# Feed-forward stage of a pre-norm transformer layer: product of gate and up kept whole on chip, one down projection

## The chip, the cores and the metric

The kernel runs on the eight cores of one Trainium2 chip. All cores run one program, which branches on the parity of the core's number. Each pair of cores takes one of the four sequences. The time is the device time of the slowest core, in microseconds (us). The engines of a core are PE (matmul), DVE (vector), ACT (scalar), POOL (GpSimd) and SP (sync); in this kernel POOL issues all loads of weights and SP all other transfers.

## What is computed

One layer, for X of 4 x 2048 tokens of width 2048:

```
x = x + attn(layernorm(x))        # 16 heads, causal, biases, output projection
h = layernorm(x)
gate = silu((wq_gate - 128) * s_gate[:, None] applied to h)     # 2048 -> 5632
up   =      (wq_up   - 128) * s_up[:, None]   applied to h      # 2048 -> 5632
x = x + (wq_down - 128) * s_down[:, None] applied to (gate * up)  # 5632 -> 2048
```

The three weights of the feed-forward part come as int32 of 0 to 255. A load casts them to bf16, and DVE subtracts 128. The scales of gate and up are per row of the hidden width, those of down per output column.

## The kernel before, in words

Even cores own tokens 0 to 1151 of a sequence (nine tiles of 128), odd cores tokens 1152 to 2047 (seven tiles), so that odd cores, whose queries see more keys, have less of the rest. `ROLES[0]` and the map `first` belong to the even cores, `ROLES[1]` and the map `last` to the odd ones. The field `first` of a role, a number, is 0 for even cores and 9 for odd cores; `if r.first` is therefore true on odd cores.

The order of work on each engine is written out by hand, one function for each engine, with semaphores between them. After attention comes the output projection (L875, `pe_o`), in four blocks of 512 output columns. DVE adds its sums to the residual `xa`, which stays in SBUF in f32. In the last block DVE normalises each tile, PE transposes it (L736) and ACT copies it out of PSUM into `at` (L660). The last tile's transposes stand between the first and the second block of gate (`pe_share`).

The feed-forward stage is then cut in groups of the hidden width (44 tiles of 128): odd cores in four groups of 12, 10, 12 and 10 tiles, even cores in six of 8, 8, 8, 8, 6 and 6. In a group, PE runs for each pair of hidden tiles one pass of gate and one of up (`pe_gu`, L900): 16 matmuls each for two rows of weights and each block of tokens, 448 wide on odd cores (two blocks), 384 on even cores (three). On an odd core a pass is 64 matmuls. ACT writes silu of the gate sums (L727), DVE multiplies them with the up sums (L578) into the tiles `a` of this group. Gate uses two PSUM banks and up two more. Then the down projection of the group runs (`pe_d`, L913): for each of the 4 x 7 (or 4 x 9) output tiles a sum over the group's tiles, in four banks. DVE adds it to `xa` (L589), and the next group adds again. In the last group SP stores each tile (L357).

Weights of gate and up are in three buffers of 1 MB (`load_gu`, L386): the load for pass i waits until pass i-3 is done. DVE subtracts 128 (L553). The down weights have four buffers, one for each 512 output columns (`load_wd`, L391). A group's weights are loaded while the group before is in its down projection. DVE subtracts 128 (L560) and multiplies by the down scale (L564) while PE is in gate and up.

## Time and profile before

| | |
|---|---|
| median of 3 runs | 1784.36 us (1779.95, 1784.36, 2121.18) |
| profiled execution, core 5 | span 1780.8 us |
| odd cores 1, 3, 5, 7 | 1777.7, 1775.6, 1780.8, 1776.8 us |
| even cores 0, 2, 4, 6 | 1760.8, 1763.3, 1759.7, 1757.6 us |
| mean granted clock of the cores | 0.993 to 0.998 of full speed |
| PE, DVE, ACT, POOL busy on core 5 | 96%, 46%, 23%, 5% |

The span is from the first to the last instruction of one core in one execution; no device time is given for that execution itself, but the span lies within the two lower runs. A busy share is that of the whole span. The gate and up of core 5 start at 974.3 us; the last down projection starts at 1716.8 us. In the rows below, a number in square brackets at the end of a row of the timeline is how long the engine was idle before it, and what released it.

### The profile page before, as it was taken

Reading aid. Unit: us, or ns where it says so; the run is one execution under the profiler, and the core shown is the slowest. Engines: PE = TensorE matmul, PEld = TensorE weight load, DVE = VectorE, ACT = ScalarE, POOL = GpSimd, SP = SyncE. Lnnn points to the kernel's source line nnn. Section 1 sums busy time; section 2 is a strip of 40 time slices with the busy share of each in tenths; the row PEclk is TensorE's granted clock in tenths of the full one; section 3 lists DMA queues with packets and bytes.
Section 4 is the critical chain, followed back from the end, with each engine's and each line's share of the span. In section 5 each row is a group of like instructions: output and inputs, shape, how many; then the busy total and the mean of one; then the engine's idle time right before and its main releaser. Section 6 shows DMA issues by size and latency. Waiting matters only on the chain.

```text
span 1780.8 us, 25081 instructions; the slowest of 8 cores (1757.6 to 1780.8 us)
## 1 busy us (share of the span) xinstructions
PE 1718.1 (96%) x9840; PEld 883.7 (50%) x9840; DVE 814.3 (46%) x1035; ACT 416.5 (23%) x577; POOL 95.3 (5%) x122
## 2 busy tenths in 40 slices
PE   3999999999999999999798999999999999999999
PEld 1545555555555555555344555445554555445544
...
GB/s 227 205 66 64 25 25 24 25 72 24 14 23 60 25 25 24 51 46 89 179 146 119 72 91 78 57 78 104 91 72 93 120 95 79 52 78 111 85 44 122
DMA packets 27529, 137.09 MB, mean 77 GB/s; under 512 B 3600, under 2 KB 3600, under 8 KB 17168
## 3 DMA queue, kind: packets, MB, share of 16 engines
...
## 4 chain that ended last, share of the span: by engine, by line
PE 90%; DVE 3%; issue 3%; DMA 2%; ACT 1%; DVEq 0%; POOL 0%; ACTq 0%; SPq 0%; POOLq 0%
PE PS L900 30%; PE PS L782 28%; PE PS L913 15%; PE PS L858 4%; PE PS L824 4%; PE PS L841 4%; PE PS L875 3%; DVE SM L500 2%; DMA AR<-wvp 1%; DMA AR<-x 1%; PE PS L736 1%; ACT AR L681 1%; PE PS L799 1%; ACT AR L660 0%; PE PS L826 0%
## 5 line engine op out<-in xcount | busy, mean ns | idle before, releaser
L782 PE MATMUL PS<-AR 128*128 128x512 bf16 (+1 forms) x2560 | 577.9, 375 | 7.6 <-ACT AR L660 7.6
L900 PE MATMUL PS<-AR 128*128 128x448 bf16 x2816 | 534.8, 353 | 0.8 <-ACT AR L727 0.8
L900 PEld LDWEIGHTS PS<-AR 128*128 128x128 bf16 x2816 | 275.7, 98 | 258.8 <-issue 2.5
L782 PEld LDWEIGHTS PS<-AR 128*128 128x128 bf16 x2560 | 242.0, 98 | 255.4 <-issue 12.1
L913 PE MATMUL PS<-AR 128*128 128x512 bf16 x1232 | 266.6, 379 | 1.3 <-DVE AR L578 1.3
L681 ACT ACTIVATE AR<-PS,SM 128x2048 bf16<-128x2048 f32 (+6 forms) x112 | 184.5, 1648 | 313.0 <-DVE SM L500 313.0
L500 DVE TENSOR_REDUCE SM<-PS 128x1 f32<-128x2048 f32 (+6 forms) x112 | 211.6, 1890 | 91.5 <-PE PS L826 88.0
L727 ACT ACTIVATE AR<-PS,SGP 128x448 f32<-128x448 f32 x88 | 55.7, 634 | 666.1 <-PE PS L900 666.1
L528 DVE COPY AR<-PS 128x1024 bf16<-128x1024 bf16 x224 | 132.1, 590 | 160.8 <-PE PS L841 160.2
L913 PEld LDWEIGHTS PS<-AR 128*128 128x128 bf16 x1232 | 120.5, 98 | 146.7 <-issue 1.7
L578 DVE SCALAR_TENSOR_TENSOR AR<-PS,SUP,AR 128x448 bf16<-128x448 f32 x88 | 60.2, 684 | 273.3 <-PE PS L900 273.3
L589 DVE TENSOR_TENSOR AR<-AR,PS 128x512 f32<-128x512 f32 x112 | 77.0, 688 | 222.9 <-PE PS L913 222.9
L841 PEld LDWEIGHTS PS<-IDT,AR 128*128 128x128 bf16 x1456 | 100.1, 98 | 63.1 <-issue 15.9
L841 PE MATMUL PS<-IDT,AR 128*128 128x128 bf16 x1456 | 118.6, 220 | 11.9 <-DVE AR L528 11.8
L824 PE MATMUL PS<-AR 128*128 128x512 bf16 (+3 forms) x400 | 97.7, 362 | 6.7 <-ACT AR L681 5.0
L858 PE MATMUL PS<-AR 128*128 128x512 bf16 (+1 forms) x448 | 84.8, 341 | 0.3
L512 DVE TENSOR_SCALAR AR<-AR,SM 128x2048 bf16<-128x2048 bf16 (+6 forms) x112 | 78.1, 697 | 12.0
L875 PE MATMUL PS<-AR 128*128 128x512 bf16 x350 | 76.4, 379 | 1.1 <-ACT AR L689 1.1
L553 DVE TENSOR_SCALAR AR<-AR 128x4096 bf16<-128x4096 bf16 x44 | 54.5, 1240 | 44.6 <-DMA AR<-wgp 34.0
L858 PEld LDWEIGHTS PS<-AR 128*128 128x128 bf16 x448 | 42.7, 98 | 37.5 <-issue 1.8
L674 ACT ACTIVATE AR<-PS 128x512 bf16<-128x512 f32 x64 | 38.1, 595 | 78.4 <-PE PS L782 78.4
L736 PE MATMUL PS<-IDT,AR 128*128 128x128 bf16 x368 | 26.6, 228 | 29.6 <-DVE AR L493 19.9
...
## 6 DMA issues: line engine op xcount, KB each, us to landing
...
AR<-wdp POOLq DMA_DIRECT2D x8, 1536.0 KB, 10.0
...
```

Source lines behind the costliest of these rows:

```text
L500: v.reduce_max(neg_max(k, i), psf[:, c0:c0 + r.width(j)], axis=AX.X, negate=True).then_inc(s_mx, 1)
L512: v.tensor_scalar_mul(p, p, row_rcp(k, i)).then_inc(s_sc, 1)
L528: v.tensor_copy(dst, src).then_inc(p_ev, 1)
L589: v.tensor_tensor(x_sl, x_sl, bank(4 + n % 4), ALU.add).then_inc(d_ev, 1)
L681: a.activation(m.pb[k % 2][:, c0:c0 + w], psf[:, c0:c0 + w], AF.Exp, bias=neg_max(k, i), scale=1.0, accum_out=row_sum(k, i)).then_inc(s_ex, 1)
L782: mm = t.matmul(out, lhs, rhs, start=(c == 0), stop=(c == NCH - 1))
L824: t.matmul(psf[:, a0:a1], q, m.kb[h % 2][:, a0 - c0:a1 - c0], start=True, stop=a1 < c1)
L841: mm = t.transpose(bank16(4)[:, col * 128:(col + 1) * 128], m.pb[k % 2][:, c0 + kt * 128:c0 + (kt + 1) * 128], IDT.ap())
L858: mm = t.matmul(bank(5)[:, q0:gw], m.vt[h // 4 % 2][:, v0:v0 + 128], m.pt[g][:, kt * gw + q0:(kt + 1) * gw], start=(kt == 0), stop=(kt == ...
L875: mm = t.matmul(bank(o_bank(n)), m.at[:, c0:c0 + 128], m.wo[dm][:, c * 512:(c + 1) * 512], start=(c == c1), stop=(c == NCH - 1))
L900: mm = t.matmul(bank(2 * up + p % 2)[:, 0:r.qw], w[:, w0:w0 + 128], m.at[:, c0:c0 + r.qw], start=(c == 0), stop=(c == NCH - 1))
L913: mm = t.matmul(bank(4 + n % 4), m.a[k][:, tt * 128:(tt + 1) * 128], m.wd[dm][:, k * 512:(k + 1) * 512], start=(k == 0), stop=(k == nk - 1))
```

## The change

- The product `a` of gate and up is kept for all 44 hidden tiles. It takes the room of the residual. So each tile of the residual is stored to a tensor `x1` in HBM (SP, once the last block of the output projection is added), and 512-column pieces of it are loaded again for the down projection, in six or seven buffers `xs`.
- There is one stage of gate and up (44 passes) and then one down projection, each output tile a sum over 44 hidden tiles. The first eight output tiles (seven on odd cores) run part by part: all of them over part 0 of the weights, then over part 1, then part 2; the others run tile by tile.
- The down weights are no longer multiplied by the scale. DVE multiplies each sum by the scale in PSUM and then adds it to the residual piece.
- Gate and up weights have two buffers in place of three, each loaded by two transfers of 512 KB. Blocks of tokens are 288 wide on even cores (four), 448 on odd cores as before. The eight PSUM banks rotate.
- The down weights of each 512 output columns are in three parts, in two sets of buffers. On odd cores part 0 of the first set is loaded ahead of the third pass's weights; parts 1 and 2 when gate and up are done.
- Two gate blocks stand before the last transposes in place of one.

The diff, without the imports of the semaphores, the even cores' map and the host's packing of the weights:

```diff
-         gt=[0, 8, 16, 24, 32, 38, 44]),
+         ni=2, hw=288, dparts=[0, 12, 28, 44]),
...
-         gt=[0, 12, 22, 34, 44]),
+         ni=1, hw=448, dparts=[0, 16, 30, 44]),
...
+            ws=[Weights(raw=b16(146944, 8192)),
+                Weights(raw=b16(98304, 8192))],
+            gh=[f32(78848, 7168)],
+            a=[b16(57344 + t * 1792, 1792) for t in range(12)] + [b16(t * 1792, 1792) for t in range(32)],
+            wd=[[b16(193024, 16384), b16(164352, 14336), b16(178688, 14336)],
+                [b16(119296, 16384), b16(135680, 14336), b16(150016, 14336)]],
+            sd=[f32(78848 + i * 2048, 2048) for i in range(2)],
+            xs=[f32(82944 + i * 2048, 2048) for i in range(7)])
...
+        def muls(r, s, q):
+            return r.nq * (s // 2) + q + 1
...
+            for tt in range(r.no):
+                s.wait_ge(o_ev, 4 * r.no + tt + 1)
+                s.dma_start(out=x1_d.ap()[tt * 128:(tt + 1) * 128, :],
+                            in_=m.xa[:, tt * 2048:(tt + 1) * 2048]).then_inc(x1s, 16)
+            nd, nx = 4 * r.no, len(m.xs)
+            s.wait_ge(x1s, 16 * r.no)
+            s.wait_ge(a_mu, r.nq * NSL)
+            load_sd(s, m, 0)
+            load_sd(s, m, 1)
+            for n in range(nx):
+                load_x1(s, r, m, n)
             for n in range(nd):
                 dm, tt = n // r.no, n % r.no
-                s.wait_ge(d_ev, (r.ngrp - 1) * nd + n + 1)
-                c0 = tt * 2048 + dm * 512
+                s.wait_ge(d_ev, n + 1)
                 s.dma_start(out=y_out.ap()[tt * 128:(tt + 1) * 128, dm * 512:(dm + 1) * 512],
-                            in_=m.xa[:, c0:c0 + 512]).then_inc(yst, 16)
-            s.wait_ge(yst, 16 * nd)
+                            in_=m.xs[n % nx]).then_inc(yst[n % nx], 16)
+                if n >= 2 and n - 2 + nx < nd:
+                    s.wait_ge(yst[(n - 2) % nx], 16 * ((n - 2) // nx + 1))
+                    load_x1(s, r, m, n - 2 + nx)
+                if tt == r.no - 1 and dm < 2:
+                    load_sd(s, m, dm + 2)
...
+        def load_wa(g, m, s):
+            c0 = s // 2 * 4096
+            w_in = wg_in if s % 2 == 0 else wu_in
+            g.dma_start(out=m.ws[s % 2].raw[:, 0:2048], in_=w_in.ap()[:, c0:c0 + 2048]).then_inc(wal[s % 2], 16)
+        def load_wb(g, m, s):
+            c0 = s // 2 * 4096 + 2048
+            w_in = wg_in if s % 2 == 0 else wu_in
+            g.dma_start(out=m.ws[s % 2].raw[:, 2048:4096], in_=w_in.ap()[:, c0:c0 + 2048]).then_inc(wbl[s % 2], 16)
+        def load_wd(g, r, m, dm, p):
+            k0, k1 = r.dparts[p], r.dparts[p + 1]
+            c0 = (dm * NHT + k0) * 512
+            g.dma_start(out=m.wd[dm % 2][p], in_=wd_in.ap()[:, c0:c0 + (k1 - k0) * 512]).then_inc(
+                wdl[3 * (dm % 2) + p], 16)
...
-            load_gu(g, r, m, 0)
-            if r.first:
-                load_gu(g, r, m, 2)
+            load_wa(g, m, 0)
+            load_wb(g, m, 0)
             g.wait_ge(c_bob, 16)
             add_bo(g, r, m, 1)
             g.wait_ge(s_mm, r.nslot)
             load_wo(g, m, 2)
             load_wo(g, m, 3)
             if r.first:
-                load_gu(g, r, m, 1)
+                load_wa(g, m, 1)
+                load_wb(g, m, 1)
             g.wait_ge(o_ev, r.no)
             for dm in (0, 2, 3):
                 add_bo(g, r, m, dm)
-            g.wait_ge(o_mm, 2 * r.no)
+            g.wait_ge(o_mm, 4 * r.no)
+            if r.first:
+                g.wait_ge(bo_ad, 4)
+                load_wd(g, r, m, 0, 0)
+            else:
+                load_wa(g, m, 1)
+                load_wb(g, m, 1)
+            for s in range(2, 2 * NSL):
+                if s % 2:
+                    g.wait_ge(u_mm, muls(r, s - 2, r.nq - 1))
+                else:
+                    g.wait_ge(g_mm, muls(r, s - 2, r.nq - 1))
+                load_wa(g, m, s)
+                load_wb(g, m, s)
+            if not r.first:
+                g.wait_ge(g_mm, r.nq * NSL)
+                load_wd(g, r, m, 0, 0)
+            g.wait_ge(u_mm, r.nq * NSL)
             load_wd(g, r, m, 0, 1)
-            g.wait_ge(o_mm, 4 * r.no)
-            if not r.first:
-                load_gu(g, r, m, 1)
-            load_wd(g, r, m, 0, 0)
             load_wd(g, r, m, 0, 2)
-            g.wait_ge(bo_ad, 4)
-            load_sd(g, m)
-            g.wait_ge(o_mm, 5 * r.no)
-            if not r.first:
-                load_gu(g, r, m, 2)
-            load_wd(g, r, m, 0, 3)
-            for grp in range(r.ngrp):
-                for i in range(2 * r.gs[grp] + 3, 2 * r.gs[grp + 1] + 3):
-                    if i < 2 * NSL:
-                        load_gu(g, r, m, i)
-                if grp + 1 < r.ngrp:
-                    for dm in range(4):
-                        g.wait_ge(d_mm, 4 * r.no * grp + r.no * (dm + 1))
-                        load_wd(g, r, m, grp + 1, dm)
+            for p in range(3):
+                load_wd(g, r, m, 1, p)
+            for dm in range(2, 4):
+                g.wait_ge(d_mm, r.no * (dm - 1))
+                for p in range(3):
+                    load_wd(g, r, m, dm, p)
...
+        def dve_shift_plain(v, m, s):
+            w = m.ws[s % 2].raw
+            v.wait_ge(wal[s % 2], 16 * (s // 2 + 1))
+            v.wait_ge(wbl[s % 2], 16 * (s // 2 + 1))
+            v.tensor_scalar_add(w, w, -128.0).then_inc(wp_cv, 1)
+        def dve_a_plain(v, r, m, s, q):
+            i, half, row = r.plain[q]
+            t = s // 2 * 2 + row
+            v.wait_ge(u_mm, muls(r, s, q))
+            v.wait_ge(g_ev, muls(r, s, q))
+            if t >= 12:
+                v.wait_ge(x1s, 16 * r.no)
+            c0 = (2 * i + half) * r.hw
+            v.scalar_tensor_tensor(m.a[t][:, c0:c0 + r.hw], bank(plain_bank(r, s, q))[:, 0:r.hw],
+                                   SUP.ap()[:, t:t + 1], quad(r, m.gh[i], row, half),
+                                   ALU.mult, ALU.mult).then_inc(a_mu, 1)
+        def dve_shift_wd(v, r, m, dm, p):
+            w = m.wd[dm % 2][p]
+            v.wait_ge(wdl[3 * (dm % 2) + p], 16 * (dm // 2 + 1))
+            v.tensor_scalar_add(w, w, -128.0).then_inc(wd_cv, 1)
+        def dve_d(v, r, m, n):
+            dm = n // r.no
+            ps = bank(d_bank(r, n))
+            x = m.xs[n % len(m.xs)]
+            v.wait_ge(d_mm, n + 1)
+            v.wait_ge(sdl[dm % 2], 16 * (dm // 2 + 1))
+            v.tensor_tensor(ps, ps, m.sd[dm % 2], ALU.mult).then_inc(d_sc, 1)
+            v.wait_ge(d_sc, n + 1)
+            v.wait_ge(xsl[n % len(m.xs)], 16 * (n // len(m.xs) + 1))
+            v.tensor_tensor(x, x, ps, ALU.add).then_inc(d_ev, 1)
...
+            dve_shift_plain(v, m, 1)
+            v.wait_ge(c_su, 16)
+            for s in range(0, 2 * NSL, 2):
+                if s:
+                    dve_shift_plain(v, m, s + 1)
+                for q in range(r.nq):
+                    if q == 1 and s + 2 < 2 * NSL:
+                        dve_shift_plain(v, m, s + 2)
+                    dve_a_plain(v, r, m, s + 1, q)
+            dve_shift_wd(v, r, m, 0, 0)
+            dve_shift_wd(v, r, m, 0, 1)
+            dve_shift_wd(v, r, m, 0, 2)
+            for n in range(4 * r.no):
+                dve_d(v, r, m, n)
+                dm, tt = n // r.no, n % r.no
+                if dm < 3 and tt in (1, 3, 5):
+                    dve_shift_wd(v, r, m, dm + 1, tt // 2)
...
+        def plain_bank(r, s, q):
+            return (0, 1, 2, 3, 6, 7, 4, 5)[(r.nq * s + q) % 8]
+        def d_bank(r, n):
+            return plain_bank(r, 2 * NSL, n)
...
+        def pe_plain(t, r, m, s, q):
+            i, half, row = r.plain[q]
+            if q == 0:
+                t.wait_ge(wp_cv, s + 1)
+            if s == 0:
+                tiles = -(-(2 * i + half + 1) * r.hw // 128)
+                t.wait_ge(ln_ev, 2 * (r.nt + tiles))
+                if q == 2:
+                    t.wait_ge(o_ev, 5 * r.no)
+            pe_bank_wait(t, r, s, q)
+            c0 = (2 * i + half) * r.hw
+            for c in range(NCH):
+                b = ((0, 2), (3, 1))[row][c // 8]
+                w = wblock(m, s, b)[:, c % 8 * 128:(c % 8 + 1) * 128]
+                h0 = c * r.own + c0
+                mm = t.matmul(bank(plain_bank(r, s, q))[:, 0:r.hw], w, m.at[:, h0:h0 + r.hw],
+                              start=(c == 0), stop=(c == NCH - 1))
+            mm.then_inc(u_mm if s % 2 else g_mm, 1)
+        def pe_bank_wait(t, r, s, q):
+            j = r.nq * s + q - 8
+            if j >= 0:
+                if j // r.nq % 2:
+                    t.wait_ge(a_mu, muls(r, j // r.nq, j % r.nq))
+                else:
+                    t.wait_ge(g_ev, muls(r, j // r.nq, j % r.nq))
...
+        def pe_d_part(t, r, m, n, p):
+            dm, tt = n // r.no, n % r.no
+            t.wait_ge(wd_cv, 3 * dm + p + 1)
+            if dm == 0 and p == 2:
+                t.wait_ge(a_mu, r.nq * NSL)
+            if p == 0:
+                if n < 8:
+                    pe_bank_wait(t, r, 2 * NSL, n)
+                else:
+                    t.wait_ge(d_ev, n - 7)
+            k0, k1 = r.dparts[p], r.dparts[p + 1]
+            for k in range(k0, k1):
+                mm = t.matmul(bank(d_bank(r, n)), m.a[k][:, tt * 128:(tt + 1) * 128],
+                              m.wd[dm % 2][p][:, (k - k0) * 512:(k - k0 + 1) * 512], start=(k == 0), stop=(k == NHT - 1))
+            if p == 2:
+                mm.then_inc(d_mm, 1)
...
-            pe_gu(t, r, m, 0, 0)
+            pe_plain(t, r, m, 0, 0)
+            pe_plain(t, r, m, 0, 1)
             pe_transpose_tile(t, m, r.nt + r.no - 1)
-            for p in range(1, 2 * r.qp):
-                pe_gu(t, r, m, 0, p)
-            for grp in range(r.ngrp):
-                for i in range(2 * r.gs[grp] + 1, 2 * r.gs[grp + 1] + 1):
-                    if i < 2 * NSL:
-                        for p in range(2 * r.qp):
-                            pe_gu(t, r, m, i, p)
-                t.wait_ge(a_mu, 2 * r.qp * r.gs[grp + 1])
-                for n in range(4 * r.no):
-                    pe_d(t, r, m, grp, n)
+            for q in range(2, r.nq):
+                pe_plain(t, r, m, 0, q)
+            for s in range(1, 2 * NSL):
+                for q in range(r.nq):
+                    pe_plain(t, r, m, s, q)
+            early = min(8, r.no)
+            for p in range(3):
+                for n in range(early):
+                    pe_d_part(t, r, m, n, p)
+            for n in range(early, 4 * r.no):
+                for p in range(3):
+                    pe_d_part(t, r, m, n, p)
```

**The instructions of PE on an odd core**, from the last tiles' transposes on. L736 and L789 are the transposes, L900 and L954 gate and up, L913 and L979 down. Before:

```order
L736 MATMUL PS<-IDT,AR 128x128 x32
L900 MATMUL PS<-AR 128x448 x16
L736 MATMUL PS<-IDT,AR 128x128 x16
L900 MATMUL PS<-AR 128x448 x816
L913 MATMUL PS<-AR 128x512 x336
L900 MATMUL PS<-AR 128x448 x640
L913 MATMUL PS<-AR 128x512 x280
L900 MATMUL PS<-AR 128x448 x768
L913 MATMUL PS<-AR 128x512 x336
L900 MATMUL PS<-AR 128x448 x576
L913 MATMUL PS<-AR 128x512 x280
```

And now:

```order
L789 MATMUL PS<-IDT,AR 128x128 x32
L954 MATMUL PS<-AR 128x448 x32
L789 MATMUL PS<-IDT,AR 128x128 x16
L954 MATMUL PS<-AR 128x448 x2784
L979 MATMUL PS<-AR 128x512 x1232
```

One block of 16 moved ahead of the last transposes, and the four down pieces became one at the end.

**The instructions of DVE on an odd core** around the beginning of the last down projection. L553 and L613 subtract 128 from gate and up weights, L578 and L623 are the products, L589, L638 and L641 treat the down sums, L630 subtracts 128 from down weights. Before:

```order
L560 TENSOR_SCALAR AR<-AR 128x5120 [waits wd_loaded3]
L564 TENSOR_TENSOR AR<-AR 128x5120 [waits wd_shifted]
L578 SCALAR_TENSOR_TENSOR AR<-PS,SUP,AR 128x448 [waits u_mm,g_ev,d_mm] x4
L589 TENSOR_TENSOR AR<-AR,PS 128x512 [waits d_mm,d_ev] x28
```

And now:

```order
L623 SCALAR_TENSOR_TENSOR AR<-PS,SUP,AR 128x448 [waits u_mm,g_ev,x1_stored] x4
L630 TENSOR_SCALAR AR<-AR 128x8192 [waits wd_loaded0]
L630 TENSOR_SCALAR AR<-AR 128x7168 [waits wd_loaded1]
L630 TENSOR_SCALAR AR<-AR 128x7168 [waits wd_loaded2]
L638 TENSOR_TENSOR PS<-PS,AR 128x512 [waits d_mm,sd_loaded0]
L641 TENSOR_TENSOR AR<-AR,PS 128x512 [waits d_scaled,x1_loaded0]
L638 TENSOR_TENSOR PS<-PS,AR 128x512 [waits d_mm,sd_loaded0]
```

The shift of the down weights' first parts stands behind the last product, and each sum has two operations.

**The instructions of POOL on an odd core** at the end of the output projection (L400 and L454 add the bias of the output projection for seven tiles). Before:

```order
L386 DMA AR<-wup 128x4096
L400 TENSOR_TENSOR AR<-AR 128x7x512 [waits o_ev,res_loaded0]
L400 TENSOR_TENSOR AR<-AR 128x7x512 [waits res_loaded2]
L400 TENSOR_TENSOR AR<-AR 128x7x512 [waits res_loaded3]
L391 DMA AR<-wdp 128x6144 [waits o_mm] x2
```

And now:

```order
L442 DMA AR<-wup 128x2048
L454 TENSOR_TENSOR AR<-AR 128x7x512 [waits o_ev,res_loaded0]
L454 TENSOR_TENSOR AR<-AR 128x7x512 [waits res_loaded2]
L454 TENSOR_TENSOR AR<-AR 128x7x512 [waits res_loaded3]
L447 DMA AR<-wdp 128x8192 [waits o_mm,bo_added]
L437 DMA AR<-wgp 128x2048 [waits g_mm]
L442 DMA AR<-wgp 128x2048
```

One load of a part of 8192 columns stands where four loads of 6144 columns were, and the loads of the third pass follow it.

## Rows read from the trace of the kernel before

**Rows 1.** Spans of the cores: core, us from first to last instruction, mean granted clock.

```profile
core 2: 1763.3 us, clock 0.994
...
core 5: 1780.8 us, clock 0.993
```

**Rows 2.** The page, part 1: busy us, share of the span, instructions.

```profile
PE 1718.1 (96%) x9840; PEld 883.7 (50%) x9840; DVE 814.3 (46%) x1035; ACT 416.5 (23%) x577; POOL 95.3 (5%) x122
```

**Rows 3.** The page, part 4: chain that ended last, shares by line.

```profile
PE PS L900 30%; PE PS L782 28%; PE PS L913 15%; PE PS L858 4%; PE PS L824 4%; PE PS L841 4%; PE PS L875 3%; DVE SM L500 2%; DMA AR<-wvp 1%; DMA AR<-x 1%; PE PS L736 1%; ACT AR L681 1%; PE PS L799 1%; ACT AR L660 0%; PE PS L826 0%
```

**Rows 4.** PE's groups by shape, core 5, then core 4: busy us, mean ns, idle before.

```profile
L900 PE MATMUL PS<-AR 128*128 128x448 bf16 x2816 | 534.8, 353 | 0.8 <-ACT AR L727 0.8
...
L913 PE MATMUL PS<-AR 128*128 128x512 bf16 x1232 | 266.6, 379 | 1.3 <-DVE AR L578 1.3
L841 PE MATMUL PS<-IDT,AR 128*128 128x128 bf16 x1456 | 118.6, 220 | 11.9 <-DVE AR L528 11.8
...
L900 PE MATMUL PS<-AR 128*128 128x384 bf16 x4224 | 688.6, 326 | 1.1 <-ACT AR L727 1.1
```

**Rows 5.** Timeline, one pass: start us, us, engine line op [idle before <-releaser].

```profile
1050.56 0.53 POOL L386 DMA_DIRECT2D AR<-wgp  x1 [11.58 <-PE PS L900]
...
1058.09 1.23 DVE L553 TENSOR_SCALAR AR<-AR 128x4096 bf16<-128x4096 bf16 x1 [0.86 <-DMA AR<-wgp]
...
1062.66 0.53 POOL L386 DMA_DIRECT2D AR<-wup  x1 [11.58 <-PE PS L900]
```

**Rows 6.** Landing of gate loads, 1020 to 1150; of up loads, 1600 to 1690.

```profile
DMA to landing us min/median/max: 7.4/7.8/10.3
...
DMA to landing us min/median/max: 7.6/8.6/14.5
```

**Rows 7.** Four pieces of the V weights, 200 to 380 us: durations, starts; landing.

```profile
L371 POOL DMA_DIRECT2D AR<-wvp x4: 527/541/557, 358.0 to 359.6; - x4
DMA to landing us min/median/max: 5.0/8.0/11.2
```

**Rows 8.** Timeline, last transposes and first blocks of gate, core 5.

```profile
972.57 0.61 PE L736 MATMUL PS<-IDT,AR 128*128 128x128 bf16 x8 [2.58 <-ACT AR L660]
...
974.29 4.29 PE L900 MATMUL PS<-AR 128*128 128x448 bf16 x16
...
979.12 1.94 ACT L660 ACTIVATE AR<-PS 128x1024 bf16<-128x1024 bf16 x2 [3.51 <-PE PS L736]
...
983.27 0.92 PE L900 MATMUL PS<-AR 128*128 128x448 bf16 x4 [0.77 <-ACT AR L727]
```

**Rows 9.** Timeline of DVE: shift and scaling of a down weight.

```profile
1003.50 1.76 DVE L560 TENSOR_SCALAR AR<-AR 128x6144 bf16<-128x6144 bf16 x1
...
1005.36 3.36 DVE L564 TENSOR_TENSOR AR<-AR 128x6144 bf16<-128x6144 bf16 x1
```

**Rows 10.** Timeline, last change from gate/up to down.

```profile
1715.78 0.68 DVE L578 SCALAR_TENSOR_TENSOR AR<-PS,SUP,AR 128x448 bf16<-128x448 f32 x1 [2.34 <-PE PS L900]
...
1716.83 60.59 PE L913 MATMUL PS<-AR 128*128 128x512 bf16 x280 [1.29 <-DVE AR L578]
```

**Rows 11.** Timeline of PE after a long idle; a stretch with mean granted clock (0.83).

```profile
875.21 1.01 PE L841 MATMUL PS<-IDT,AR 128*128 128x128 bf16 x8 [4.34 <-DVE AR L528]
876.01 3.19 PE L799 MATMUL PS<-AR 128*128 128x512 bf16 x7
...
860.00:890.00 30.00, 22.52 (x114) 10.97 (x112) 13.97 (x15) 4.21 (x6) 10.83 (x7) 0.83 0.57 137
```

**Rows 12.** Transfers by kind: KB each, median us from issue to landing.

```profile
AR<-wdp POOLq DMA_DIRECT2D x8, 1536.0 KB, 10.0
...
AR<-wop POOLq DMA_DIRECT2D x4, 2048.0 KB, 13.6
```

**Rows 13.** The end: last sum on the timeline; the stores of the output.

```profile
1777.60 0.69 DVE L589 TENSOR_TENSOR AR<-AR,PS 128x512 f32<-128x512 f32 x1 [1.47 <-PE PS L913]
...
y<-AR SPq DMA_DIRECT2D x28, 256.0 KB, 2.2
```

203 lines of the change are left out of this document (63 added, 140 removed).

## The prediction

> **What bounds the kernel now.** First the spans of the cores [rows 1]: the slowest is core 5, an odd core (896 tokens); the slowest even core (1152 tokens) is 17.5 us shorter. The time is that of the slowest core, so the odd cores decide, and the even ones have 17.5 us to spare. Then the busy shares of core 5 [rows 2]: PE 96%, every other engine under half. Then the chain of waits [rows 3]: 30% of the span is PE on L900 (gate and up) and 15% on L913 (down), the two lines that change, and the largest share that is not PE's is 3% for DVE. Then the groups by shape [rows 4]: 448 columns take 534.8 us / 2816 = 189.9 ns each, 512 columns 266.6 / 1232 = 216.4 ns, on the even core 384 columns 688.6 / 4224 = 163.0 ns. At 2.4 GHz the columns alone are 186.7, 213.3 and 160 ns, so about 3 ns lie over them. The same rows give the waits before these groups: 0.8 us for ACT and 1.3 us for DVE in the whole feed-forward stage of core 5. **There are 2.1 us of waiting to win, no more.** The change can give PE fewer waits than that, or new ones.
>
> One thing in the code decides who loads what: `if r.first` tests a number, 0 for even and 9 for odd cores. So the odd cores, not those whose map is called `first`, load the first up weights and part 0 of the down weights ahead; the order of POOL's instructions shows it.
>
> **What the change costs an odd core, part by part.**
>
> *Matmuls.* 2816 of 448 columns and 1232 of 512, before and after. Term 0.
>
> *Weight buffers, three to two.* A pass is 64 matmuls; 1062.66 - 1050.56 = 12.10 us lie between two issues on POOL [rows 5]. A load had two passes to land. Now the load for pass s+2 starts when pass s ends, and must be landed and shifted (1.23 us) when pass s+1 ends: 12.10 - 1.23 - 0.15 for the hand-overs leaves 10.7 us. In the stretch 1020 to 1150 us the 1 MB gate loads took 7.4 to 10.3 us, median 7.8 [rows 6]. Each load is now issued as two of 512 KB. The nearest rows are the four 512 KB pieces of the V weights, issued back to back from 358.0 to 359.6: landing 5.0 (I take it for the first) to 11.2 us (the last) after their own issue [rows 7]. The last thus lands at 12.8 us after the first issue, 2.6 us for each piece after the first, and two pieces land at 7.6 us, as one of 1 MB does. Bounds per pass: 0, or 12.8 - 10.7 = 2.1 us if two pieces took as long as four. I take 0, since 7.6 and even 10.3 are under 10.7. While DVE waits for such a load, three products queue behind it; PE comes back to their banks only 24 us later, since eight banks now rotate. Nobody waits.
>
> *Start of the stage.* Before, one block of 16 matmuls ran, then the last transposes, and the next block covered ACT's copies (979.12, 1.94 us for two); PE lost 0.77 us before it went on at 983.27 [rows 8]. Now both first blocks run ahead of the transposes, which move by one block (16 x 189.9 ns = 3.04 us) with ACT's copies: 979.12 + 3.04 + 1.94 = 984.10, and PE some 0.3 us later, 984.4. Term +1.1. Bounds: 0, or +2.2 if the half clock that this place shows (4.29 us for a block against 3.04 and the last one's tail of 0.15) comes a second time.
>
> *Between gate/up and down.* Five changes of stage go and one stays. None had a wait but the 1.3 us above, so nothing comes back. The scaling of the down weights leaves DVE (3.36 us each [rows 9]), and two operations per output tile come for one; DVE was behind no one there, and with 1.5 us in 9.5 (44 x 216.4 ns) per tile it is still not. Term 0, covered by PE's own matmuls; without that cover it would be 28 x 0.8 us.
>
> *Start of down.* Before, weights were ready and PE waited 1.29 us for the last product: it began 1715.78, took 0.68, PE went on at 1716.83, 0.37 behind its end [rows 10]. Now DVE shifts part 0 (128x8192) behind that product. A shift of 4096 columns takes 1.23 us, of 6144 columns 1.76 [rows 5, 9]; another 2048 make 2.29. With starts overlapping by 0.1, it ends at 1716.36 + 2.29 = 1718.65, PE goes on at 1719.02: 3.5 us in place of 1.3. Term +2.2. Bounds +1.1 (as a 4096 shift) and +3.3 (as the 3.36 us operation).
>
> *Clock.* Where PE had idled 4.34 us, seven matmuls of 512 columns took 3.19 us, against 7 x 216.4 ns and a tail of 0.16, 1.67; the mean granted clock of 860 to 890 us is 0.83 [rows 11], so part of it went at 1.2 GHz. After 2.58 us of idling a block took 4.29 instead of 3.19 us [rows 8]. The 3.5 us gap lies between them. I take the second price, 1.1, with half the difference to the first, 0.4: +1.5. Bounds 0 and 2.8, both prices.
>
> *Feeding down.* Part 0 lasts 7 tiles x 16 x 216.4 ns = 24.2 us. Parts 1 and 2 (1.75 MB each) are issued when gate/up ends; 2 MB take 13.6 us, 1.5 MB 10.0 [rows 12], against 7.8 for 1 MB, so about 5.6 us per further MB. Part 1 lands after 12 us, part 2 after 22, the next quarter (5.5 MB) after 53; they are wanted at 28, 49 and 70 us. Price 0. The residual goes out through SP while PE runs the fourth block of the output projection and the first pass; it comes back under the 66 us of the first quarter.
>
> *The end.* Before: one sum of 0.69 us at 1777.60 and stores of 2.2 us [rows 13]. Now a scaling comes ahead of the sum, by a semaphore; two chained operations of DVE start 0.10 us after each other's end (1003.50 + 1.76 and 1005.36 [rows 9]). Term 0.69 + 0.10 = +0.8.
>
> **Sum:** 0 + 1.1 + 0 + 2.2 + 1.5 + 0 + 0.8 = **+5.6 us**, for core 5 a span of 1786.4. Even core: 5632 matmuls of 288 columns. From 448 to 384 columns the price falls by 26.9 ns, 0.42 per column, so 163.0 - 96 x 0.42 = 122.7 ns: 691.0 us for 688.6, +2.4. Its stage start gains 1.1 (eight banks and more blocks behind the transposes), down starts 1.8 later (a 6144 shift), clock and end as above: +5.4, at most 1763.3 + 5.4 = 1768.7. It stays behind. The profiled span, 1780.8, is 0.9 us over the lowest run and 3.6 under the median of the runs, 1784.36, so I add the sum to the median: **1790 us**.
>
> **Rivals.**
>
> *Loads too late (slower).* With two buffers each of 42 passes waits as soon as a load lands after 10.7 us. For: one took 10.3, and one 14.5 with down loads ahead of it [rows 6]. Against: medians of 7.8 and 8.6, and down loads are not in front of them any more. At a landing of 11.5 us it costs 42 x 0.8 = 34 us, 1824 with the rest: from there on it is over 2%. At 12.8 it is 42 x 2.1 = 88 us, 1878. Chance 5%, and 8% for a milder form, ten passes late by 1 us, 1800.
>
> *Narrow blocks too dear (slower, even cores).* From 122.7 + 17.7 / 5632, 126 ns, an even core is the slowest. The price is at least 163.0 x 0.75 = 122.3 ns. The nearest rows below 384 columns are the transposes of 128: 118.6 us / 1456 = 81.5 ns in the mean [rows 4], 28 over their columns; as such 288 columns would take 148 ns, 142 us more in all, 1911. Against: eight transposes in a row took 0.61 us, latency and all [rows 8]; the mean holds the latency of many short rows. Chance 2%. A rule of the Trainium skill speaks for this rival: TensorE: Matmul & The Clock Gate, section Back-to-back issue gap, gives a stream of weight load and matmul about 81 ns at 128 columns and 131 at 512. By an estimate on that line 288 columns cost 102 and 384 cost 114 ns, and the even core pays 5632 x 102 - 4224 x 114 ns = 93 us. The trace does not bear the rule out: its 384 and 512 columns take 163.0 and 216.4 ns [rows 4].
>
> *Down weights starve PE (slower).* Each quarter's loads would have to come 14 us after they are wanted, three times: +42, 1832. Nothing in [rows 12] is near. Chance 2%.
>
> *Nothing new shows (same).* Only the scaling at the end is seen: +0.8, 1785. Chance 16%.
>
> *Faster by over 2%.* Needs 36 us where PE waits for 2.1: 1%.
>
> **How the numbers follow.** The forecast, +2 to +10 us, has 66%. 2% (36 us) is about what a measurement of this kernel can tell from no change. Runs lie some 4 us apart. The range goes from nothing new on a low run, 1781, to the milder late loads on a high one, 1806; 10% lie outside with the strong rivals and the last case, and some scatter. Faster 0.01, same 0.90, slower 0.09.
>
> **What the new profile would show.** Right: on an odd core 2816 matmuls at 190 ns with no wait between passes, gate/up loads landing near 8 us, one wait of the down line for the shift of 3 to 4 us and slow matmuls behind it; on even cores 123 ns per matmul. Wrong: PE waiting for the shift in every pass; 288 columns at 126 ns or more, with an even core the slowest; waits in the down line for parts 1 and 2. Each of these would carry the time over the range.

## The result, and the profile after

The changed kernel takes 1791.76 us (median of 21 runs), the kernel before 1783.98 us (21 runs on the same chip). The ratio is 1.0038, 95% interval 1.0028 to 1.0048. So it is slower by 6.8 us, which is real, and far under 2%. The forecast was 1790 us, with +5.6 us as its sum. The first profiled execution of the changed kernel was disturbed, as other executions of either kernel now and then are, so its profile is taken from another execution (the first experiment), and disturbed ones are left out of all comparisons.

Below are cores of that execution: the core, its span, its mean granted clock. They answer to [rows 1].

```profile
core 2: 1766.4 us, clock 0.994
core 3: 1790.8 us, clock 0.993
core 4: 1766.7 us, clock 0.994
core 5: 1785.2 us, clock 0.995
```

An odd core is still the slowest, and the even ones are 24 us behind. Next the busy times and the chain of waits of core 3, from its page, as in [rows 2, 3]:

```profile
PE 1721.7 (96%) x9840; PEld 885.6 (49%) x9840; DVE 725.5 (41%) x959; ACT 416.7 (23%) x577; POOL 111.3 (6%) x161
...
PE PS L954 29%; PE PS L835 28%; PE PS L979 15%; PE PS L911 4%; PE PS L877 4%; PE PS L894 4%; PE PS L934 3%; DVE SM L559 2%; DMA AR<-wvp 1%; PE PS L789 1%; ACT AR L735 1%; PE PS L852 1%; DMA AR<-wup 1%; DMA AR<-x 0%; ACT AR L714 0%
```

DVE works 89 us less than before (814.3 us in [rows 2]), and POOL issues 161 instructions where it issued 122. Neither shows in the time. The chain is what it was: gate and up (L954, before L900) and down (L979, before L913) are PE's own matmuls. The two groups by shape on core 3 (columns as in [rows 4]) hold most of the loss:

```profile
L954 PE MATMUL PS<-AR 128*128 128x448 bf16 x2816 | 534.0, 353 | 3.0 <-ACT AR L714 1.9 <-DVE AR L613 1.1
...
L979 PE MATMUL PS<-AR 128*128 128x512 bf16 x1232 | 267.4, 380 | 3.4 <-DVE AR L630 3.4
```

And on the even core 2:

```profile
L954 PE MATMUL PS<-AR 128*128 128x288 bf16 x5632 | 691.3, 286 | 0.0
```

PE waited 2.1 us in these groups before [rows 4]. It now waits 6.4 us: 1.9 for ACT's copies, 1.1 for the shift of gate and up weights, 3.4 for the shift of part 0 of the down weights.

**Where the 6.8 us lie.** The whole feed-forward stage, from the first gate matmul to the end of the span, took 806.0, 806.2, 806.5 and 805.3 us on cores 1, 3, 5, 7 before (mean 806.0), and now 812.7, 812.9, 812.0 and 813.2 (mean 812.7): +6.7 us. So the stage holds all of it. The stages before it did not change, yet they scatter by some 5 us from one execution to the next: the stage began at 969.4 to 974.3 us before, and at 973.2 to 977.9 in this execution. One span is therefore no measure of 1 us. The experiments are read by two numbers: the length of this stage in the profiled execution, and the span of an odd core as a mean over all its comparable executions, which has a standard error of 0.4 to 1.2 us in most runs and about 2 us with late loads. The kernel before ran beside the experiments on each of their three chips, and its odd cores took 1777.6, 1778.3 and 1777.2 us there. Of the kernel before, the latter is 1777.6 us (even cores 1760.7). Of the changed kernel it is 1784.2 (even 1765.4): +6.6 and +4.7.

### The profile page after: what moved, and what is told of

Same layout as the page of the kernel before. It is cut to its first block, busy times and chain, and to the rows that moved or that the text cites. A ratio compares the mean times of both kernels' runs of the same rounds, so it can differ in the third digit from the quotient of the medians.

```text
span 6484.9 us, 25037 instructions; the slowest of 8 cores (1765.8 to 6484.9 us)
## 1 busy us (share of the span) xinstructions
PE 6446.3 (99%) x9840; PEld 2103.3 (32%) x9840; DVE 722.7 (11%) x959; ACT 429.6 (7%) x577; POOL 110.9 (2%) x161
## 4 chain that ended last, share of the span: by engine, by line
PE 99%; DMA 0%; DVE 0%; issue 0%; ACT 0%; POOL 0%; DVEq 0%; ACTq 0%; SPq 0%; POOLq 0%
PE PS L835 32%; PE PS L954 31%; PE PS L979 16%; PE PS L877 5%; PE PS L911 5%; PE PS L894 5%; PE PS L934 4%; PE PS L852 1%; PE PS L789 1%; PE PS L879 0%; DMA AR<-wvp 0%; DMA AR<-x 0%; ACT AR L714 0%; DVE AR L587 0%; DVE AR L630 0%
## 5 line engine op out<-in xcount | busy, mean ns | idle before, releaser
L835 PE MATMUL PS<-AR 128*128 128x512 bf16 (+1 forms) x2560 | 2110.9, 1083 | 5.7 <-ACT AR L714 5.7
L954 PE MATMUL PS<-AR 128*128 128x448 bf16 x2816 | 2023.3, 1001 | 1.4 <-ACT AR L714 1.4
L954 PEld LDWEIGHTS PS<-AR 128*128 128x128 bf16 x2816 | 623.6, 221 | 1398.7 <-issue 1398.7
L979 PE MATMUL PS<-AR 128*128 128x512 bf16 x1232 | 1011.5, 1104 | 3.4 <-DVE AR L630 3.4
L835 PEld LDWEIGHTS PS<-AR 128*128 128x128 bf16 x2560 | 558.7, 221 | 1276.2 <-issue 1269.9
L979 PEld LDWEIGHTS PS<-AR 128*128 128x128 bf16 x1232 | 272.7, 221 | 742.0 <-issue 742.0
L894 PEld LDWEIGHTS PS<-IDT,AR 128*128 128x128 bf16 x1456 | 286.2, 221 | 276.9 <-issue 258.1
L894 PE MATMUL PS<-IDT,AR 128*128 128x128 bf16 x1456 | 360.7, 485 | 4.1 <-DVE AR L587 4.1
L877 PE MATMUL PS<-AR 128*128 128x512 bf16 (+3 forms) x400 | 329.9, 1030 | 0.0
L911 PE MATMUL PS<-AR 128*128 128x512 bf16 (+1 forms) x448 | 307.3, 947 | 0.0
L934 PE MATMUL PS<-AR 128*128 128x512 bf16 x350 | 288.5, 1104 | 1.1 <-ACT AR L743 1.1
L623 DVE SCALAR_TENSOR_TENSOR AR<-PS,SUP,AR 128x448 bf16<-128x448 f32 x88 | 60.2, 684 | 1766.6 <-PE PS L954 1766.6
L911 PEld LDWEIGHTS PS<-AR 128*128 128x128 bf16 x448 | 97.5, 220 | 196.6 <-issue 195.2
L934 PEld LDWEIGHTS PS<-AR 128*128 128x128 bf16 x350 | 77.1, 221 | 205.4 <-issue 205.2
L638 DVE TENSOR_TENSOR PS<-PS,AR 128x512 f32<-128x512 f32 x28 | 19.6, 699 | 929.7 <-PE PS L979 929.7
L877 PEld LDWEIGHTS PS<-AR 128*128 128x128 bf16 x400 | 82.4, 215 | 118.8 <-issue 114.2
L789 PE MATMUL PS<-IDT,AR 128*128 128x128 bf16 x368 | 80.9, 481 | 18.8 <-DVE AR L552 16.9
L852 PE MATMUL PS<-AR 128*128 128x512 bf16 x98 | 84.4, 1104 | 0.0
```

The source lines that it names most:

```text
L789: mm = t.transpose(bank16(4 + half)[:, c * 128:(c + 1) * 128], m.pb[i % 2][:, (half * 8 + c) * 128:(half * 8 + c + 1) * 128], IDT.ap())
L835: mm = t.matmul(out, lhs, rhs, start=(c == 0), stop=(c == NCH - 1))
L852: mm = t.matmul(bank(6 + n % 2), m.at[:, c0:c0 + 128], m.wo[0][:, c * 512:(c + 1) * 512], start=(c == 0), stop=(c == OH - 1))
L877: t.matmul(psf[:, a0:a1], q, m.kb[h % 2][:, a0 - c0:a1 - c0], start=True, stop=a1 < c1)
L894: mm = t.transpose(bank16(4)[:, col * 128:(col + 1) * 128], m.pb[k % 2][:, c0 + kt * 128:c0 + (kt + 1) * 128], IDT.ap())
L911: mm = t.matmul(bank(5)[:, q0:gw], m.vt[h // 4 % 2][:, v0:v0 + 128], m.pt[g][:, kt * gw + q0:(kt + 1) * gw], start=(kt == 0), stop=(kt == ...
```

## The experiments

**Theory.** The loss is four small pieces that lie one after another on PE: the copies at the start of the stage, the shift of part 0 at the start of down with the half clock that follows, a few late weight buffers, and the scaling at the end. **Rival A:** the loss is in the weight stream, with two buffers or two DMAs for each load, and is spread over all passes. **Rival B:** it is in the narrow blocks or in the second operation on each output tile.

### The changed kernel again

No edit.

> The changed kernel once more, as it stands, on the chip on which the other three of this call run. Both theories: 5 to 8 us over the kernel before (ratio 1.003 to 1.0045). Its undisturbed profile should show on an odd core a wait of the first gate blocks of 1.8 us for ACT, a wait of the down line of 3.4 us for the shift, a piece of half clock behind it, and 0.9 us more at the end.

The ratio is 1.0030 (1.0016 to 1.0044), the median 1791.39 us. This is the execution whose rows stand above.

### The shift of part 0 one block earlier

DVE shifted part 0 behind the last product. Here it does so ahead of the last product.

```diff
+                    if q == r.nq - 1 and s + 2 == 2 * NSL:
+                        dve_shift_wd(v, r, m, 0, 0)
                     dve_a_plain(v, r, m, s + 1, q)
-            dve_shift_wd(v, r, m, 0, 0)
```

> One edit: DVE shifts part 0 of the down weights ahead of the last product, not behind it. Theory A (the change lost its time at a few places, each as the prediction priced it): part 0 does not need the last product, and the banks that the first tiles want are free, so the down line waits for nothing: the 3.4 us go, and with them the half clock (1.2 us): 4.6 us less than the changed kernel, 1 to 3 us over the kernel before. Theory B (the loss is spread, by more traffic or by the earlier stages being longer, and the wait before down is incidental): 2 us less at most, since something else, a bank or the last product, ends the wait about as late.

First the changed kernel, timeline of core 3 at the start of down, as in [rows 10]:

```profile
1516.10 0.68 DVE L623 SCALAR_TENSOR_TENSOR AR<-PS,SUP,AR 128x448 bf16<-128x448 f32 x1 [2.34 <-PE PS L954]
1516.40 3.80 POOL L447 DMA_DIRECT2D AR<-wdp  x4 [23.16 <-PE PS L954]
1516.70 2.32 DVE L630 TENSOR_SCALAR AR<-AR 128x8192 bf16<-128x8192 bf16 x1
...
1519.28 1.01 PE L979 MATMUL PS<-AR 128*128 128x512 bf16 x2 [3.42 <-DVE AR L630]
```

Then this one:

```profile
1506.47 2.28 DVE L630 TENSOR_SCALAR AR<-AR 128x8192 bf16<-128x8192 bf16 x1
1508.89 0.68 DVE L623 SCALAR_TENSOR_TENSOR AR<-PS,SUP,AR 128x448 bf16<-128x448 f32 x1
...
1509.01 1.24 PE L980 MATMUL PS<-AR 128*128 128x512 bf16 x5 [0.36 <-DVE AR L630]
```

Its group by shape on the same core:

```profile
L980 PE MATMUL PS<-AR 128*128 128x512 bf16 x1232 | 266.1, 379 | 0.4 <-DVE AR L630 0.4
```

The wait falls from 3.42 to 0.36 us, and the same 1232 matmuls take 266.1 us in place of 267.4: the piece at half clock is gone. The stage falls to a mean of 807.35 us (-5.3), and the mean span of an odd core to 1778.6 (-5.6). The ratio is 1.0011 (0.9999 to 1.0023). I had expected -4.6. In the mean of the four odd cores the wait falls by 3.0 us and the busy time of the down group by 1.6 (267.7 to 266.1), which makes 4.6. The other 0.65 us of the stage are waits for late gate and up weights, 0.8 us in the changed kernel's profile and 0.15 in this one. The edit does not touch them, so they are scatter between executions. The start of down is where most of the loss lay.

### The last transposes behind one block

```diff
             pe_plain(t, r, m, 0, 0)
-            pe_plain(t, r, m, 0, 1)
             pe_transpose_tile(t, m, r.nt + r.no - 1)
-            for q in range(2, r.nq):
+            for q in range(1, r.nq):
```

> One edit: only one gate block ahead of the last transposes, as in the kernel before. Theory A: the second block (3.04 us) covers ACT's two copies (0.7 + 1.94 us), and with eight banks no wait for a bank follows: the 1.8 us go, 1.8 us less than the changed kernel. Theory B: 0 to 0.5 us.

Timeline of PE and ACT around the last transposes, changed kernel, core 3, as in [rows 8]:

```profile
977.91 6.93 PE L954 MATMUL PS<-AR 128*128 128x448 bf16 x32
984.68 1.06 PE L789 MATMUL PS<-IDT,AR 128*128 128x128 bf16 x16
...
985.38 1.94 ACT L714 ACTIVATE AR<-PS 128x1024 bf16<-128x1024 bf16 x2 [6.14 <-PE PS L789]
...
987.66 2.62 PE L954 MATMUL PS<-AR 128*128 128x448 bf16 x13 [1.93 <-ACT AR L714]
```

And with one block ahead of them:

```profile
975.80 3.82 PE L954 MATMUL PS<-AR 128*128 128x448 bf16 x16
979.46 1.06 PE L789 MATMUL PS<-IDT,AR 128*128 128x128 bf16 x16
980.35 12.84 PE L954 MATMUL PS<-AR 128*128 128x448 bf16 x67
```

The wait of 1.93 us is gone altogether, since the next block follows the transposes at once and covers ACT. The stage is 3.6 us shorter in the one profile, the mean span of an odd core 3.0 us (18 spans), against an expectation of -1.8. There is no ratio for it; two executions took 1785.4 us in the mean. It is less even than before, where 0.77 us was lost here [rows 8]. Of the 3.6 us, the rows of the four odd cores show 1.8 for this wait, 0.6 for fewer late weight buffers (0.8 to 0.2 us), 0.6 less busy time in the down group (267.7 to 267.1) and 0.4 less in gate and up. The late buffers and the down group are not where the edit is. So 1.8 us is what the edit is shown to give back; the rest is in part scatter.

### Both

Both diffs together.

> Both edits. Theory A: 4.6 + 1.8 = 6.4 us less than the changed kernel, so level with the kernel before or 1 us under it: it has none of the 2.1 us of waits of before, and 0.9 us more at the end. Theory B: 3 to 6 us over the kernel before remain.

The ratio is 1.0001 (0.9986 to 1.0015), the median 1783.73 us; an odd core takes 1777.3 us in the mean, the stage 805.5. All the loss is gone, with two weight buffers, 288-token blocks, split loads and the scaling still in. It is level with the kernel before and does not beat it; no version here does.

### Without the scaling of the sums

The multiplication by the down scale is left out, so the output lacks that factor.

```diff
-            v.tensor_tensor(ps, ps, m.sd[dm % 2], ALU.mult).then_inc(d_sc, 1)
-            v.wait_ge(d_sc, n + 1)
```

> The changed kernel without the multiplication of the down sums by their scale (it is left out, so the output lacks that factor). Theory A: only the last tile's scaling lies on the path, so the time falls by the 0.87 us that lie between the starts of scaling and sum in the profile (the prediction had 0.8); the odd cores' mean falls by 0.9 us from 1784.2. Theory B (VectorE's second operation per tile also holds up its shifts or PE): the down line's busy time falls as well, 2 us or more in all.

The end of the changed kernel on core 3, timeline, as in [rows 13]:

```profile
1786.88 0.70 DVE L638 TENSOR_TENSOR PS<-PS,AR 128x512 f32<-128x512 f32 x1 [7.94 <-PE PS L979]
1787.76 0.69 DVE L641 TENSOR_TENSOR AR<-AR,PS 128x512 f32<-128x512 f32 x1 [0.17 <-DVE PS L638]
```

The scaling and the sum start 0.88 us apart. Without the scaling an odd core takes 1783.3 us, -0.9 (ratio 1.0024, 0.9996 to 1.0051). A difference of 0.9 us is no larger than the standard error of such a difference, and the two ran on different chips, so the 0.88 us of the rows carry this reading. The down group of this run, by shape:

```profile
L977 PE MATMUL PS<-AR 128*128 128x512 bf16 x1232 | 267.8, 381 | 3.5 <-DVE AR L630 3.5
```

It costs PE as much with DVE doing one operation for each output tile as with two. By the rows, what the scaling costs is its last instance, and Rival B has lost its second half.

### Loads one block and two blocks later

A load for pass s+2 waits until pass s is done. Here it waits until one more block (16 matmuls, 3.03 us), or two, of pass s+1 are done. That shortens the time to land from about 12.1 to 9.1 and to 6.1 us, and is how the margin of two buffers is measured.

```diff
-                    g.wait_ge(u_mm, muls(r, s - 2, r.nq - 1))
+                    g.wait_ge(g_mm, muls(r, s - 1, 0))
                 else:
-                    g.wait_ge(g_mm, muls(r, s - 2, r.nq - 1))
+                    g.wait_ge(u_mm, muls(r, s - 1, 0))
```

The second kernel has `muls(r, s - 1, 1)` in both.

> The load for pass s+2 waits until the first block of pass s+1 is done, so it is issued one block later: 3.03 us on odd cores, 1.97 on even ones. It measures the margin of two buffers. By the prediction a load has 10.7 us and takes 7.6, so 3.1 us of margin are just used up: a wait of 0 to 0.3 us in most passes and more in those with a late landing, 5 to 25 us over the changed kernel. If the margin is larger (two pieces land faster than one of 1 MB), no difference; if it is already used up (the waits of 0.6 to 1.1 us seen in the changed kernel are typical), 3 us in each of 42 passes, 127 us more.

> The same, two blocks later: 6.05 us on odd cores, 3.94 on even ones. By the prediction each pass of an odd core lasts 6.05 + 7.6 + 1.23 + 0.15 = 15.0 us in place of 12.1: 42 x 2.9 = 123 us more, 1912 us, with a wait for DVE's shift in every pass; even cores need 12.9 of their 15.8 us and stay as they are. If a landing takes 6.9 us, 94 us more; if it takes 9, 182 us more.

One block later takes 1890.53 us, ratio 1.0574 (1.0498 to 1.065); an odd core is at 1882.3 us, +98, where I had expected 5 to 25. Two blocks later took 2046.46 us in its one run, +260 us for an odd core against an expected 123. Both expectations missed. The waits of PE in core 3 (us in total, times, longest), with one block:

```profile
PE PS L954 <- DVE AR L613: 67.2, 42, 3.6
```

And its group by shape:

```profile
L954 PE MATMUL PS<-AR 128*128 128x448 bf16 x2816 | 558.3, 360 | 69.1 <-DVE AR L613 67.2 <-ACT AR L714 1.8
```

All 42 passes wait, 67.2 to 81.2 us on the four odd cores (mean 73.4, 1.75 a pass), and the group's busy time rises from 534.0 to 558.3 us. The timeline of one pass shows the second part and the row of a stretch under it its clock (the number behind the busy times of the five engines is the mean granted clock):

```profile
1102.43 0.53 POOL L437 DMA_DIRECT2D AR<-wgp  x1 [13.02 <-PE PS L954]
...
1112.00 1.23 DVE L613 TENSOR_SCALAR AR<-AR 128x4096 bf16<-128x4096 bf16 x1 [9.25 <-DMA AR<-wgp]
...
1113.49 13.95 PE L954 MATMUL PS<-AR 128*128 128x448 bf16 x64 [2.51 <-DVE AR L613]
```

```profile
1099.00:1480.00 381.00, 336.01 (x1685) 166.58 (x1683) 64.36 (x79) 33.11 (x52) 27.42 (x52) 0.96 0.42 72
```

The issue is at 1102.43, DVE starts the shift 9.57 us later and PE goes on at 1113.49, 11.06 us after the issue. Its 64 matmuls then take 13.95 us; at full clock they take 64 x 189.6 ns and a tail, 12.3 us. So this wait of 2.51 us costs 4.2. Not every wait has such a price: on the same core the passes behind waits of 2.13 and 2.44 us also took 13.95 us, those behind 2.05 and 2.16 us took 12.27. With two blocks, the waits and the stretch:

```profile
PE PS L954 <- DVE AR L613: 173.0, 42, 6.5
```

```profile
1099.00:1480.00 381.00, 296.63 (x1340) 140.53 (x1339) 52.84 (x65) 25.40 (x40) 22.13 (x42) 0.87 0.33 58
```

The waits are 173.0 to 176.8 us; the remaining 85 us go with a granted clock of 0.87. The changed kernel in the same stretch has:

```profile
1099.00:1480.00 381.00, 379.93 (x2009) 196.19 (x2007) 79.42 (x95) 40.31 (x64) 32.68 (x62) 1.00 0.49 86
```

What follows: a load needs 9.1 us and 1.75 of waiting, so 10.9 us from the end of a pass to PE's next matmul in the mean, and two buffers give 12.1. The mean margin in this run is 1.2 us, where the prediction had 3.1. Rival A is therefore near, and yet not what happened: in its profile an odd core of the changed kernel waits for one or two of its 42 passes.

### Narrower blocks on odd cores

```diff
-         ni=1, hw=448, dparts=[0, 16, 30, 44]),
+         ni=2, hw=224, dparts=[0, 16, 30, 44]),
...
-            gh=[f32(78848, 7168)],
+            gh=[f32(78848 + i * 3584, 3584) for i in range(2)],
```

The buffer of the gate sums becomes two of half the size; nothing else changes.

> Odd cores with four blocks of 224 tokens in place of two of 448: 5632 matmuls of 224 columns, as even cores have 5632 of 288. It measures the price of narrower blocks on the cores that decide. By the row slope (columns at 2.4 GHz and some 3 ns) a matmul takes 96.4 ns, 5632 x 96.4 = 542.9 against 534.1 us: 8 to 9 us more than the changed kernel, less up to 1.8 us that smaller first blocks save at the start. If a matmul cannot be shorter than its weight load of 98 ns, 552 us and 18 us more. By the rule of the Trainium skill (TensorE: Matmul & The Clock Gate, section Back-to-back issue gap), 93 ns by an estimate on the line between its two figures, 10 us less than by the slope.

Groups by shape of core 3:

```profile
L954 PE MATMUL PS<-AR 128*128 128x224 bf16 x5632 | 540.4, 259 | 1.1 <-ACT AR L779 0.8 <-DVE AR L613 0.3
L979 PE MATMUL PS<-AR 128*128 128x512 bf16 x1232 | 266.1, 379 | 3.2 <-DVE AR L630 3.2
```

224 columns take 540.4 / 5632 = 96.0 ns, which is the slope of [rows 4] carried on (122.7 - 64 x 0.42 = 95.8), and the two halves cost 192.0 ns where one block of 448 costs 189.6. Twice the matmuls cost 6.4 us of busy time. An odd core takes 1787.3 us, +3.1 (ratio 1.0049, 1.0023 to 1.0076), where 8 to 9 less up to 1.8 were expected; that missed. Part of the difference has rows: the start of the stage waits less (0.8 us on core 3 and nothing on the others, in place of 1.8), and after the wait of 3.2 us the down group shows no half clock on three of the four odd cores (266.1 us; 267.8 on core 7). Rival B loses its first half, since 288 columns on the even cores lie on the same line.

### One transfer for each load

The load of 1 MB is one transfer of 4096 columns and not two of 2048, once on the kernel with loads one block later and once on the kernel with both repairs.

```diff
-            g.dma_start(out=m.ws[s % 2].raw[:, 0:2048], in_=w_in.ap()[:, c0:c0 + 2048]).then_inc(wal[s % 2], 16)
+            g.dma_start(out=m.ws[s % 2].raw, in_=w_in.ap()[:, c0:c0 + 4096]).then_inc(wal[s % 2], 16)
...
-                load_wb(g, m, s)
...
-            v.wait_ge(wbl[s % 2], 16 * (s // 2 + 1))
```

> The kernel with the load one block later, but each load as one transfer of 1 MB in place of two of 512 KB. There every pass of an odd core waited, 1.6 to 1.9 us, so a change of the landing shows 42 times. The prediction took two pieces to land when one of 1 MB does. If so, the waits stay within 0.3 us per pass of those (70 to 80 us in all) and the odd cores at 1882 us within 12. If the split costs a landing its second issue of 0.5 us, 21 us less wait and some half clocks fewer, 1850 us. If the split helps, more than 1895.

> Both edits (shift of part 0 ahead of the last product, one block ahead of the last transposes), and each load as one transfer. Two buffers leave some passes with a late landing (0.2 to 1.1 us of wait for the shift on each odd core). If one transfer lands like two, 1777 us in the mean of the odd cores as with both edits alone, within 1 us; if it lands 0.5 us earlier, those waits go, 0.5 to 1 us less.

With late loads, where every pass waits, an odd core goes from 1882.3 to 1869.7 us (8 spans of the second), -12.6; the ratio to the kernel before is 1.0556 (1.0535 to 1.0577). PE's waits on core 3, before the first comma in total:

```profile
PE PS L949 <- DVE AR L608: 65.7, 42, 3.3
```

Over the four odd cores the waits fall from a mean of 73.4 to 66.0 us and the busy time of the group from 562.4 to 556.2. That is 0.3 us for each of 42 passes, 0.18 of it as waiting. It falls between the two forecasts (1882 within 12, and 1850). The two kernels ran on different chips, and single cores overlap: they wait 67.2 to 81.2 us with two transfers and 61.6 to 71.7 with one. So two transfers of 512 KB may cost a little, where the prediction took them to be equal; it is not shown. With both repairs it is 1.0004 (0.9993 to 1.0014), 1777.9 us for an odd core against 1777.3. No odd core waits for a shift in gate and up there; with two transfers they wait 0 to 1.1 us. That is one execution of each. Where the loads are in time, one or two makes no difference in the span.

## Why the prediction was right, and where a step missed

**Matmuls.** Term 0. 534.0 us / 2816 = 189.6 ns now, 189.9 in [rows 4]. Right. The even core's 5632 matmuls took 691.3 us, 122.7 ns each, where 691.0 and 122.7 ns stood. The even cores' spans rose by 4.7 us, forecast 5.4, with no wait in gate and up. Right.

**Start of the stage.** Term +1.1. The wait rose from 0.77 us to between 1.84 and 1.93 on the odd cores. Right. Taking the extra block back removes it.

**Weight buffers.** Term 0, by a margin of 3.1 us (10.7 to land less 7.6). **This step was mis-sized.** Between POOL's first issue and the start of the shift, 42 loads of core 3 show 7.5 to 10.9 us, in the middle 8.4. A pass of the changed kernel and its late one, timeline of core 3, in place of [rows 5]:

```profile
1103.38 0.53 POOL L437 DMA_DIRECT2D AR<-wup  x1 [11.05 <-PE PS L954]
...
1112.22 1.23 DVE L613 TENSOR_SCALAR AR<-AR 128x4096 bf16<-128x4096 bf16 x1 [8.53 <-DMA AR<-wup]
...
1299.81 33.46 PE L954 MATMUL PS<-AR 128*128 128x448 bf16 x176
...
1321.70 0.53 POOL L437 DMA_DIRECT2D AR<-wup  x1 [11.05 <-PE PS L954]
1322.54 0.54 POOL L442 DMA_DIRECT2D AR<-wup  x1 [0.31 <-issue]
...
1332.62 1.23 DVE L613 TENSOR_SCALAR AR<-AR 128x4096 bf16<-128x4096 bf16 x1 [10.53 <-DMA AR<-wup]
...
1333.82 0.53 POOL L437 DMA_DIRECT2D AR<-wgp  x1 [10.74 <-PE PS L954]
1334.10 6.21 PE L954 MATMUL PS<-AR 128*128 128x448 bf16 x32 [0.84 <-DVE AR L613]
```

The first took 8.84 us and PE did not wait. The second took 10.92, its second transfer issued 0.31 us late, and PE waited 0.84. The hand-overs were sized at 0.15 us in all. They are 1333.82 - (1299.81 + 33.46) = 0.55 from the end of PE's pass to POOL's issue, and 1334.10 - 1332.62 - 1.23 = 0.25 from the end of the shift to PE. So the limit is 12.1 - 1.23 - 0.55 - 0.25 = 10.1 us and not 10.7, and 10.92 less 10.1 is the wait of 0.8 us. One or two loads in 42 pass it, at a cost of 0.6 to 1.1 us on the four odd cores, +0.8 in the mean. The sentence that nobody waits was therefore wrong. This did not carry the time out of the forecast, but the margin is what the rival of late loads hangs on, and with 3 us less to land the loss was 98 us and not a few. Its chances, 5% and 8%, rested on a margin that is not there.

**Between gate/up and down.** Term 0, the scaling covered by PE. Right: the down group costs the same without it.

**Start of down.** Term +2.2. 3.42 us in place of 1.29, +2.1; the shift of 8192 columns took 2.32 us, forecast 2.29. Right.

**Clock.** Term +1.5. The mean of the four odd cores fits; the working does not carry it. The prices that the prediction reads are 1.1 and 3.19 - 1.67 = 1.5 us, and 1.1 with half the difference is 1.3. The down group takes 267.4 us on core 3 and 267.8 on the other odd cores, against 266.1 where the shift is early: 1.6 in the mean. (The 266.6 us of [rows 4] hold no such price. They are four stretches, each with a tail that overlaps what follows, and 280 matmuls take the same with the wait of 1.29 us before them, 60.59 us in [rows 10], as without, in this row of the same core of the kernel before:)

```profile
1328.18 60.60 PE L913 MATMUL PS<-AR 128*128 128x512 bf16 x280
```

The stretch behind the wait on core 3 (1.0 is full clock):

```profile
1519.00:1523.00 4.00, 3.72 (x11) 1.41 (x12) 0.02 (x1) 0.00 (x0) 1.73 (x4) 0.62 0.86 141
```

The granted clock is 0.62 there, so most of these 4 us ran at 1.2 and not 2.4 GHz. But the price does not follow from the wait. Core 7 of the kernel with one block ahead of the transposes waits the same 3.4 us, and its group and the stretch behind the wait are:

```profile
L979 PE MATMUL PS<-AR 128*128 128x512 bf16 x1232 | 266.1, 379 | 3.4 <-DVE AR L630 3.4
```

```profile
1511.50:1515.50 4.00, 3.78 (x18) 1.79 (x19) 0.00 (x0) 0.00 (x0) 1.66 (x4) 1.00 1.16 173
```

The clock is full there and the price is nothing. Of the 24 profiles of an odd core that have this wait of 3.4 us with 448-column blocks, 21 show 267.4 to 267.8 us, two 266.1 and one 269.0. The kernel before had shown it too: the block that took core 5 4.29 us behind 2.58 us of idling [rows 8] took core 7 3.19 us behind the same idling. So the prediction's bounds from 0 were well chosen, and a single value of this term is partly luck. What decides it is open.

**Feeding down.** Term 0, and PE waits for no down weights in the changed kernel. The path was mis-sized all the same: parts 1 and 2 were forecast to land after 12 and 22 us. Their shifts, core 3:

```profile
1534.37 2.03 DVE L630 TENSOR_SCALAR AR<-AR 128x7168 bf16<-128x7168 bf16 x1 [15.35 <-DMA AR<-wdp]
...
1544.93 2.03 DVE L630 TENSOR_SCALAR AR<-AR 128x7168 bf16<-128x7168 bf16 x1 [8.53 <-DMA AR<-wdp]
```

That is 18 and 28.5 us after the first issue at 1516.40, and 2 us later they are shifted. They are wanted 28 and 49 us after it, so some 8 and 18 us remain. The residual was the tighter path. The prediction had it come back under the 66 us of the first quarter. In the kernel with both repairs, where the down projection starts earlier after gate and up, DVE waits for its pieces on every odd core (2 to 22 us in total), and core 3 shows what follows from it:

```profile
1568.89 0.69 DVE L641 TENSOR_TENSOR AR<-AR,PS 128x512 f32<-128x512 f32 x1 [6.60 <-DMA AR<-x]
...
1575.83 2.02 DVE L630 TENSOR_SCALAR AR<-AR 128x7168 bf16<-128x7168 bf16 x1
...
1578.00 4.26 PE L980 MATMUL PS<-AR 128*128 128x512 bf16 x19 [0.83 <-DVE AR L630]
```

The sum waits 6.60 us for its piece, DVE then works with hardly a pause up to the shift of part 2 of the second quarter, and PE waits 0.83 us for that shift. In the changed kernel itself only core 5 waits for such a piece, 0.5 us, and PE does not.

**The end.** Term +0.8. 0.88 us between the starts of scaling and sum, 0.9 less without the scaling. Right by the rows; the spans alone cannot show so small a term.

Together the measured terms are 1.1 + 0.8 + 2.1 + 1.6 + 0.9 = 6.5 us of the 6.7 that the stage grew. The rest, 0.2 us, is within the scatter. So the sum of +5.6 was near by its three large terms; the 0.8 us of late buffers, which it put at nothing, are most of what it lacks. In the kernel with both repairs the gain in the stage (7.2 us) is smaller than the two apart (5.3 and 3.6), so part of each is scatter, as the late buffers are.

**The rivals.** Late loads in their milder form were ten passes by 1 us; it was one or two passes. Narrow blocks: 122.7 ns is under the 126 that decided. The rule of the Trainium skill that speaks for that rival (TensorE: Matmul & The Clock Gate, section Back-to-back issue gap, about 81 ns at 128 columns and 131 at 512) is not borne out by the runs: 96.0, 122.7, 189.6 and 216 ns at 224, 288, 448 and 512 columns. By an estimate on its line, 224 columns would take 93 ns, close to the measured number, but the line rises by 0.13 ns a column, a third of the 0.42 that the four numbers show; so flat a line was what would have made an even core the slowest. (The 10 us that the expectation with 224 columns takes off for 93 ns are against the changed kernel's group of 534 us; against the slope's 542.9 they are 19.) Starved down weights did not come, and the case of only the scaling did not either, since the 2.1 and 1.1 us of waiting did.
